# Adding the attention mask of seven transposed score tiles on VectorE (DVE) instead of with a TensorE matmul

## The diff under test

For the tiles n in `MASKED_LATE` TensorE makes the scores alone. DVE adds the mask while it moves the tile from PSUM to the ring slot in SBUF, and ACT takes the exponential in place in SBUF. The PSUM bank of such a tile is free once DVE has read it.

```diff
+    MASKED_LATE = [18, 19, 20, 21, 22, 24, 26]
...
-                if n >= len(X_BANK):
-                    pe.wait_ge(exp_done, n - len(X_BANK) + 1)
+                former = n - len(X_BANK)
+                if former in MASKED_LATE:
+                    pe.wait_ge(st_masked, MASKED_LATE.index(former) + 1)
+                elif former >= 0:
+                    pe.wait_ge(exp_done, former + 1)
                 b = bank[X_BANK[n % len(X_BANK)]]
-                pe.matmul(b[:], identb[:], maskT[:, 2 * ip:2 * ip + 2, half * TOK:(half + 1) * TOK], start=True, stop=False)
+                late = n in MASKED_LATE
+                if not late:
+                    pe.matmul(b[:], identb[:], maskT[:, 2 * ip:2 * ip + 2, half * TOK:(half + 1) * TOK], start=True, stop=False)
                 for k in range(2):
                     i = 2 * ip + k
                     last = pe.matmul(b[:, k * TOK:(k + 1) * TOK], KA[:, head, i * P:(i + 1) * P],
-                                     QA[:, head, half * TOK:(half + 1) * TOK], start=False, stop=(k == 1))
+                                     QA[:, head, half * TOK:(half + 1) * TOK], start=(late and k == 0), stop=(k == 1),
+                                     skip_group_check=late)
...
             def exponential(n):
+                if n in MASKED_LATE:
+                    act.wait_ge(st_masked, MASKED_LATE.index(n) + 1)
+                    act.activation(PT[:, n % NP_RING, :], PT[:, n % NP_RING, :], ACT.Exp).then_inc(exp_done, 1)
+                    return
...
+            def mask_scores(n):
+                u, ip = n // NX_U, n % NX_U // G
+                half = unit[u][0]
+                dve.wait_ge(maskT_ready, half + 1)
+                dve.wait_ge(pv_done, n // G - 1)
+                dve.wait_ge(st_done, n + 1)
+                dve.tensor_tensor(PT[:, n % NP_RING, :].rearrange("p (i t) -> p i t", i=2),
+                                  bank[X_BANK[n % len(X_BANK)]][:].rearrange("p (i t) -> p i t", i=2),
+                                  maskT[:, 2 * ip:2 * ip + 2, half * TOK:(half + 1) * TOK], ALU.add).then_inc(st_masked, 1)
...
+            mask_scores(18)
+            mask_scores(19)
             normalise(1)
+            mask_scores(20)
+            mask_scores(21)
+            mask_scores(22)
             second_norms(0)
+            mask_scores(24)
             second_norms_b(0)
+            mask_scores(26)
             expert_in(0)
```

More of the change, by code:

```diff
@@ L193, in gnn_ffn_kernel @@
         nmax_in_first = sem("nmax_in_first")
+        st_masked = sem("st_masked")
         st_done, exp_done, pv_done, o_ready = sem("st_done"), sem("exp_done"), sem("pv_done"), sem("o_ready")
```

## What the kernel has to compute

```python
def _L0_gnn_ref(h_target, h_neigh, adjacency, edge_types, Wq, bq, Wk, bk, Wv, bv, Wo, bo, E):
    ...
    scores = jnp.einsum('bhd,bnhd->bhn', q, k) / np.sqrt(DH).astype(np.float32)
    mask = adjacency[:, None, :] == 0
    scores = jnp.where(mask, jnp.float32(-1000000000.0), scores)
    attn = jax.nn.softmax(scores, axis=-1)
    attn = jnp.where(mask, jnp.float32(0.0), attn)
    out = jnp.einsum('bhn,bnhd->bhd', attn, v).reshape(Bt, d)
    return out @ Wo.T + bo
...
x = x + _L0_gnn_ref(_layernorm(x, axis=-1), L0_gnn_h_neigh, adj, adj, ...)
...
x = x + _L0_ffn_ref(_layernorm(x, axis=-1)[None], L0_ffn_Wr, L0_ffn_br, ...)[0]
```

## Baseline

| what | before |
|---|---|
| median of 3 runs | 117.6 us |
| the profiled execution: its time / its span | 117.76 us / 115.9 us |
| PE (TensorE matmul) busy | 109.2 us, 94% |
| DVE busy | 76.3 us, 66% |
| ACT busy | 77.3 us, 67% |
| chain that ended last, share of PE / ACT / DVE | 77% / 7% / 5% |
| L483, mask matmul, 32 times | 12.4 us busy |
| L777, exponential from PSUM, 32 times | 18.1 us busy, 596 ns each |
| L917, DVE maxima over 128x512, 32 times | 21.6 us busy, 690 ns each |

### One profiled run, no edit

The page is one execution under the profiler, slowest core; times in us unless marked ns, Lnnn a source line. Parts: engine busy times, 40 slices in busy tenths (PEclk is TensorE's granted clock), DMA queues, the critical chain, the costliest instruction groups (busy, mean ns, idle before and its releaser), DMA issues.

```text
span 115.9 us, 2430 instructions
## 1 busy us (share of the span) xinstructions
PE 109.2 (94%) x838; PEld 89.0 (77%) x838; DVE 76.3 (66%) x264; ACT 77.3 (67%) x163; POOL 33.6 (29%) x45
## 2 busy tenths in 40 slices
PE   5699999888999999999999999999999999999991
PEld 2275656555675677667689999999899999999991
DVE  5775799889557875166976695959956456662221
ACT  2974799638989777678698476655645655655630
POOL 5574499648112430040206145402000000000000
PEclk9999999999999999999999999999999999999999
DMA  1999800670420060330000000000000100000001
GB/s 36 285 350 378 335 5 4 24 190 4 123 61 0 11 174 4 91 93 0 6 0 0 0 6 3 0 0 0 6 0 3 45 6 0 0 0 0 0 6 45
DMA packets 8457, 6.64 MB, mean 57 GB/s; under 512 B 644, under 2 KB 6878, under 8 KB 8446
## 3 DMA queue, kind: packets, MB, share of 16 engines
q1 hardware_dynamic: 7310, 5.89, 15.8%
q0 software_dynamic: 192, 0.14, 2.1%
q10 hardware_dynamic: 944, 0.46, 1.3%
HBM read 6.20 MB, written 0.26 MB: 56 GB/s over the span
## 4 chain that ended last, share of the span: by engine, by line
PE 77%; ACT 7%; DMA 7%; DVE 5%; issue 2%; POOL 1%; DVEq 0%; ACTq 0%; POOLq 0%
PE bank L588 23%; PE bank L574 7%; PE bank L575 7%; PE bank L576 6%; PE bank L501 6%; PE bank L483 6%; PE bank L486 5%; PE bank L446 3%; DMA row_e<-in_L_gnn_E_dram 3%; DMA QA<-nmaxT 3%; ACT KA L749 3%; PE bank L400 2%; PE bank L710 2%; ACT QA L749 1%; PE bank L423 1%
## 5 line engine op out<-in xcount | busy, mean ns | idle before, releaser
L826 ACT ACTIVATE PT<-bank,cols 128x256 f32<-128x256 f32 x64 | 30.1, 476 | 19.0 <-PE bank L576 19.0
L588 PE MATMUL bank<-w_sb,PT 128*128 128x128 f32 x240 | 36.5, 275 | 0.0
L588 PEld LDWEIGHTS bank<-w_sb,PT 128*128 128x128 f32 x240 | 31.8, 191 | 0.0
L917 DVE CUSTOM_DVE_ANT_0 junk<-bank,maskb 128x512 bf16<-128x512 f32 x32 | 21.6, 690 | 5.7 <-PE bank L446 5.5
L574 PE MATMUL bank<-xe_part,w_part 128*128 128x256 f32 x64 | 23.3, 364 | 0.0
L777 ACT ACTIVATE PT<-bank 128x512 f32<-128x512 f32 x32 | 18.1, 596 | 5.7 <-PE bank L486 5.2
L1036 DVE SCALAR_TENSOR_TENSOR acc<-bank,wexp,acc 128x128 f32<-128x128 f32 x32 | 9.8, 346 | 14.8 <-PE bank L588 14.0
L486 PE MATMUL bank<-QA,KA 96*128 96x256 f32 x64 | 18.2, 376 | 0.0
L575 PE MATMUL bank<-xe_part,w_part 128*128 128x256 f32 x64 | 18.0, 282 | 0.0
L576 PE MATMUL bank<-xe_part,w_part 128*128 128x256 f32 x64 | 18.0, 281 | 0.0
L326 POOL TENSOR_TENSOR w_part<-w_sb,w_part 128x512 fp32r<-128x512 f32 x8 | 10.3, 1290 | 20.4 <-ACT w_part L785 20.4
(11 more groups left out here) (149 smaller groups left out, 149.1 us busy)
## 6 DMA issues: line engine op xcount, KB each, us to landing
w_sb<-in_L_ffn_W_dram SPq DMA_DIRECT2D x16, 256.0 KB, 4.8
adj_sb<-in_adj_dram SPq DMA_DIRECT2D x2, 512.0 KB, 6.0
hn_sb<-in_L_gnn_h_neigh_dram ACTq DMA_DIRECT2D x1, 256.0 KB, 3.9
x_sb<-in_x_dram SPq DMA_DIRECT2D x1, 128.0 KB, 3.1
x_sb<-in_x_dram ACTq DMA_DIRECT2D x1, 128.0 KB, 3.6
out_dram<-acc SPq DMA_DIRECT2D x1, 128.0 KB, 1.8
out_dram<-acc SPq DMA_DIRECT2D x2, 64.0 KB, 1.5
w_sb<-in_L_gnn_Wk_dram SPq DMA_DIRECT2D x1, 64.0 KB, 3.6
```

The source lines that it names most:

```text
L588: last = pe.matmul(bank[S_BANK[m % 2]][:, t * P:(t + 1) * P], hid[:, n % NH_RING, t * P:(t + 1) * P], w2_sb[:, e, c, :], start=(c == 0 and ...
L826: act.activation(hid[:, n % NH_RING, :], bank[X_BANK[(NU * NX_U + n) % len(X_BANK)]][:, 0:TOK], ACT.Gelu, bias=cols[:, C_B1 + n % HALF_E:C ...
L917: dve.tensor_tensor_reduce(out=junk[:, n % 2, :], in0=bank[S_BANK[n % 2]][:], in1=maskb[:, unit[u][0] * HT + t, :], scale=1.0, scalar=-3e3 ...
```

## Expected

The prediction took queue order on DVE and ACT to delay the router matmul by 1.5 us, with the removed 1.6 us becoming idle time: 117.6 + 1.5 = 119.1 us, taken as 119.0, range 117.6 to 120.0.

## On the chip

New time over old: 1.0173, so slower.

The changed kernel takes 119.61 us (median of 4 runs, 118.92 to 119.85), beside 117.09 us for the kernel before in the same runs (116.52 to 117.8). The ratio is 1.0173, with a 95% interval of 1.0123 to 1.0222: it is slower by more than 1%. The ratios of this document are estimated from the undisturbed (fast) runs of both kernels, and are not the quotient of the two medians, which would be 1.0215 here. The profiled execution took 119.55 us at a span of 117.4 us; before it was 117.76 at 115.9. So 1.5 us of the difference lie inside the span, and 0.3 us outside it (119.55 - 117.4 = 2.15, against 1.86), where the profile shows nothing. The time outside the span was 2.1 to 2.2 us in all four runs of the changed kernel.

A forecast was written before the change was run, and what follows sets the result against it.

The forecast's parts named there:

- The removed matmuls bring next to nothing: On TensorE ahead of the router matmul: the seven removed mask matmuls' 1.6 us turn into idle time.
- TensorE waits at two points before the change: Around the change: TensorE nearly full, waiting at two points for a normalise-to-route chain over DVE and ACT; no size given.
- The size of an addition: On DVE: each of seven additions over 128x512 takes about 0.69 us, estimated 4.8 us together.
- The chain, step by step: From normalise to router: projection and second norm 0.8 us late, copy of xn2T 1.8 us, router matmul 1.5 us.
- The copy of `o_natT`: On ACT behind exponential 21: copy of the normalised output starts near 49.05 us, where it started at 47.40.
- addition 24 hides in the wait for GpSimd: On DVE: addition 24 mostly falls into time already spent waiting for GpSimd; no size given.
- The shift stays to the end: In the expert stage, bounded by TensorE: it keeps the router matmul's delay of 1.5 us.
- the sum: Whole kernel: 117.6 us plus the router matmul's delay of 1.5 gives 119.1 us, taken as 119.0.
- The other side: Whole kernel: much shorter additions or slack in the two ACT copies give 116.0 us; faster by over 1% had 0.10.
- That term of the prediction: On TensorE: the seven removed mask matmuls are worth 7 x 0.23 us, 1.6 us together, if TensorE keeps them.

## Review

### Why the prediction was right

The prediction was 119.0 us, with a range of 117.6 to 120.0, and slower by over 1% as the likeliest outcome. Measured: 119.61 us and a ratio of 1.0173 (1.0123 to 1.0222).

**The main cause.** Each engine works its queue in order, and the additions stand in front of the chain that carries the first half of the tokens from attention to the experts. Most of the loss goes over ACT: its copies of `o_natT` and `xn2T` stand behind exponentials 21 and 26, which now wait for DVE additions of 0.68 us each. With only those two copies moved ahead of the waiting exponentials, and all additions kept, the kernel took 118.38 us in place of 119.61, and the router matmul came at 53.83 us in place of 55.01 (before: 53.51). The 0.32 us left there are nearly all one addition (tile 22) that stands ahead of the second norm on DVE, as the trace has it; another 0.15 us comes between the router and the first expert matmul. With the addition of tile 26 alone taken back, the distance from the transpose of the second norm to the router matmul fell by 0.64 us, from 2.07 to 1.43 (before: 1.20); the kernel's time (119.43 us) was not told apart from 119.61, as it spent about 0.4 us more outside the span.

The Trainium skill, "PSUM — Partial Sum Buffer", section "Engine vs sequencer instructions", says that "ScalarE/VectorE/GpSimdE queues are strict FIFO"; these traces agree, for TensorE had ended the transposes that the `xn2T` copy reads at 53.38 us, and ACT stood idle for 0.49 us all the same, did exponential 26 at 53.96 and began the copy only at 54.50.

**The removed matmuls bring next to nothing: held.** The prediction said that all seven lie ahead of the router matmul and turn into idle time. Put back on TensorE beside the additions, they left the kernel at 119.66 us, and moved the steps of the chain by about 0.12 us. Its picture that TensorE waits at two points before the change is loose, though: between 44.4 and 58 us it was busy for 13.53 of 13.60 us, and the waits opened only when work was taken off it.

**The size of an addition: held.** It was taken from the maxima of the same shape (0.69 us, so 4.8 us for seven); it took 0.68 us, and DVE's busy time rose by 4.3 us.

**The chain, step by step.** Said: the projection and the second norm 0.8 us late, the copy of `xn2T` 1.8, the router matmul 1.5. Measured: 0.53 and 0.64, 1.72, and 1.50. The copy of `o_natT` ahead of them was over-sized: it was said to begin near 49.05 us and began at 48.78. Additions 20 and 21 ended at 48.22 and not at 48.45, for they began 0.11 us earlier than said, and the two took 1.28 us together. The error shrank along the chain. The second norm began 0.15 us earlier than said, and the copy of `xn2T` 0.1 us (54.50 against 54.6), which a longer wait between that copy and the router matmul made up (0.15 us, where 0.07 was left). That the router matmul came at 1.50 us, as said, is so in part luck. That addition 24 hides in the wait for GpSimd held: it ended at 52.04 us, and DVE then stood idle for another 0.24 us until GpSimd was done.

**The shift stays to the end: held inside the span.** The first expert matmul is 1.57 us late, and the span is 1.5 us longer. Too small was the sum, which took the whole difference to be in the span: the profiled execution has another 0.3 us outside it, which these steps can't explain, and why it is there stays open. That, and a median of the kernel before of 117.09 in place of 117.6, is why 2.5 us lie between the medians and 1.5 were forecast; by the ratio it is 2.0 us. The 117.09 lies between two pairs of runs (116.52 and 116.58, 117.6 and 117.8), and thirteen later runs of that kernel had a median of 117.68.

**The other side.** The prediction named 116.0 us if TensorE kept its 1.6 us. Leaving out the seven matmuls with nothing in their place gave 116.75 us, against 117.68 for the kernel before in the same runs, and moved the first expert matmul by only 0.52 us. In the trace the whole prize was a third of the busy time that was removed, because TensorE waits for DVE at two points of the stretch (0.38 and 0.39 us) as soon as it has less to do. That term of the prediction was three times too large.

### What to carry to other kernels

An engine that reads 94% busy can still be the one that waits. Before moving work off it, look for the next point at which it joins another engine's chain: here seven matmuls of 0.23 us (1.6 us together) were worth 0.52 us in the trace when nothing was put in their place, and 0.12 us beside the additions. Work that moves to another engine should be priced by what stands behind it in that engine's queue, and in the queues that wait for it: additions of 0.68 us on DVE made an ACT copy 1.72 us late that had no need of them. If such work has to move, put the copies of the critical chain ahead of the operations that wait, which gave back 1.2 us here. Even so the change did not pay: that kernel took 118.38 us, 0.6% more than the kernel before (interval 0.3% to 0.9%).

### What the runs showed of the hardware

The start of this kernel can run in two ways, and this makes two traces hard to compare. The first line is from the profile of the changed kernel, the second from that of the kernel with addition 26 taken back; the code is the same there.

```profile
7.57 2.08 PE L402 MATMUL bank<-msgT,wT 128*128 128x512 f32 x2
```

```profile
7.01 1.10 PE L402 MATMUL bank<-msgT,wT 128*128 128x512 f32 x2
```

The same two matmuls take little more than half the time in the second. In both, TensorE had done its warm-up matmuls from 1.18 us for 3.17 us and then been idle for about 0.97 us (the next matmul began at 5.32 and 5.30 us), and in both the granted clock from 5 to 10 us reads 1.00, the level of 2.4 GHz. So the profile's clock doesn't show what differs, and what decides between the two stayed open. In the other five profiles of this study these matmuls were slow. The lead is 1.33 us at the first matmul of the attention's maxima (11.63 us in place of 12.96) and 1.50 us at the transpose of the normalised output (45.57 in place of 47.07), as much as the change itself: two traces of such a kernel are compared by distances between steps, not by times from the start of the span.

An exponential over 128x512 takes 631 ns from SBUF and 597 ns from PSUM (medians of 7 and 25), so that reading the tile in place in SBUF doesn't repay ACT for the wait.
